# The last chunk's first memory product placed around the last ancestor matmuls, and the last row block added and stored in halves

## The chip, the cores and the metric

The kernel is one program on the 8 cores of one Trainium2 chip. Each core takes one of the 8 batches (4096 rows of 1024 values) and there is no exchange between cores. The metric is the device time, in microseconds, of the slowest core.

## The reference

Per batch there are two layers. The first is a self attention with a distance bias and a binarized feed-forward network. The second, in which the change lies, takes the layer norm of its input and adds two products to the input:

```python
    xn = _layernorm(x, axis=-1)
    x = x + _L1_attn_ref(xn, ...) + _L1_ffn_ref(xn, ...)

# _L1_attn_ref: the memory
    v = v_real.astype(jnp.complex64)               # v_real = x @ Wv.T
    memory_trace = jnp.cumsum(v * rotors[None, :, :], axis=1)
    retrieved = jnp.real(memory_trace * jnp.conj(rotors)[None, :, :])
    return retrieved @ Wo.T

# _L1_ffn_ref: 8 binary trees of depth 7
    logits = x @ W_in.T + b_in
    decisions = (logits > 0)
    acts = jax.nn.silu(logits)
    ...                                            # dmap: 1 at the nodes of the path taken
    masked = acts * jax.lax.stop_gradient(dmap)
    out = masked.reshape(B, WIDTH) @ W_out.T
```

So each output row is the input row, plus (retrieved memory) times Wo, plus (masked tree activations) times W_out.

## The kernel before

Three stages run one after the other on each core: attention, feed-forward, and `stage_fg`, which is the second layer. `stage_fg` goes over 8 chunks q of 512 rows (NCH = 8), and each chunk has 4 row blocks s of 128 rows, so there are 32 row blocks i = 4q + s (NTT = 32). The work of each engine is written out by hand in a program of its own (`pe_prog`, `dve_prog`, `act_prog`, `pool_prog`, `sync_prog`); each engine runs its program strictly in the order written, and semaphores tie the engines together.

TensorE, for one chunk (`pe_prog`):

- `logits(q, p)` makes two tiles of 128 tree nodes by 512 rows in the four PSUM tiles `ps`, 16 matmuls (L1610). There are 8 trees p (TREE_PAR = 8), so 16 tiles (NTILE = 16).
- `ancestors(q, p)` makes, in the two halves of the PSUM tile `pm`, how many decisions on the way to each node agree, 2 matmuls (L1621). It stands one tree behind: after `logits(q, p)` comes `ancestors(q, p - 1)`. Each half of `pm` is free again when DVE has read it.
- `v_tiles(q + 1)` makes the values of the next chunk's memory, 64 matmuls (L1591). `ancestors(q, 7)` stands in the middle of them. The last chunk has no `v_tiles`, so there `ancestors(7, 7)` follows `ancestors(7, 6)` at once.
- Then the output. For each row block s and each half n of 512 output columns, `from_tree` has 16 matmuls (msk by wout, L1626) and `from_memory` 8 (rr by wo, L1633), all 24 in one accumulation group. Even s go to the PSUM tile `po` (2 banks), odd s to `pm` (2 banks). The first `from_tree` of a chunk waits for all 16 masks of it (`dve_msk`).

VectorE (DVE): `tensor_scalar` at L1774 makes the decisions `dec`; `masks(q, p)` at L1759 compares the two halves of `pm` and multiplies by the activations, giving two tiles of `msk`; `rotor` does the memory of the next chunk ahead of time and writes `rr` (L1739); `evict(i)` at L1751 adds the finished row block i (128 x 1024) to the rows of the input in `xo` and raises `dve_ev`. ScalarE (ACT) makes the activations (L1693).

SyncE (SP) stores each finished row block, one DMA of 512 KB (L1544), and loads the next input rows (L1549). At the very end it waits for the last stores on all four `xo` buffers (L1551).

In the last chunk `rotor(7, 3)` was done in chunk 6, ahead of the add of row block 26, so nothing is left of the memory's own work.

Of the kernel before, what the change touches and what calls it, by code (L numbers as in the profile page):

```python
# [18 lines left out]
D = 1024  # L19
T = 4096  # L20
NKT = 8
NTT = 32
NCH = 8
# [5 lines left out]
NTILE = 2 * TREE_PAR  # L29
# [1453 lines left out]
def stage_fg(ctx, xn1_dram, x1_dram, out_dram):  # L1483
# [4 lines left out]
    wv, wo, win, wout, xn = fg["wv"], fg["wo"], fg["win"], fg["wout"], fg["xn"]  # L1488
# [3 lines left out]
    msk, rr, xo = fg["msk"], fg["rr"], fg["xo"]  # L1492

    def sem(name):
        return es.enter_context(nc.semaphore("fg_" + name))
# [4 lines left out]
    po = es.enter_context(nc.psum_tensor("fg_po", [128, 1024], F32))  # L1500
    ps0 = es.enter_context(nc.psum_tensor("fg_ps0", [128, 512], F32))
    ps1 = es.enter_context(nc.psum_tensor("fg_ps1", [128, 512], F32))
    pm = es.enter_context(nc.psum_tensor("fg_pm", [128, 1024], F32))
# [5 lines left out]
    ld_x1 = [sem("ld_x1%d" % b) for b in range(4)]  # L1509
    st_out = [sem("st_out%d" % b) for b in range(4)]  # L1510
    pe_l, pe_m, pe_v, pe_o = sem("pe_l"), sem("pe_m"), sem("pe_v"), sem("pe_o")
    act_s, act_v, act_t = sem("act_s"), sem("act_v"), fg_sem["act_t"]
    dve_dec, dve_msk, dve_ev = sem("dve_dec"), sem("dve_msk"), sem("dve_ev")
    dve_p, dve_q, dve_s, dve_m, dve_r = sem("dve_p"), sem("dve_q"), sem("dve_s"), sem("dve_m"), sem("dve_r")
# [4 lines left out]
    def load_xn(sync, q):  # L1519
        b = q % 2  # L1520
        sync.dma_start_transpose(
            out=xn[:, (1 - b) * NKT * 512:(2 - b) * NKT * 512].rearrange("p (k t) -> p k t", k=NKT),
            in_=xn1_dram[q * 512:(q + 1) * 512, :]).then_inc(ld_xn[b], 16)

    def sync_prog(sync):
        d = ctx.t

        last = NTT - 1
        sync.wait_ge(ff["dve_n"], NTT)
        sync.dma_start(out=xn1_dram[last * 128:(last + 1) * 128, :], in_=ff["xnb"][:, 3 * D:4 * D]).then_inc(ff["st_n"][3], 16)  # L1530
        for i in range(4):
            sync.wait_ge(ff["st_x"][i], 16 * NCH)
            sync.dma_start(out=xo[:, i * D:(i + 1) * D], in_=x1_dram[i * 128:(i + 1) * 128, :]).then_inc(ld_x1[i], 16)

        for q in range(NCH):
            if 1 <= q < NCH - 1:
                sync.wait_ge(pe_l, NTILE * q)
                for b in range(4):
                    sync.wait_ge(ff["st_n"][b], 16 * (q + 2))
                load_xn(sync, q + 1)  # L1540
            for s in range(4):
                i = 4 * q + s
                sync.wait_ge(dve_ev, i + 1)
                sync.dma_start(out=out_dram[i * 128:(i + 1) * 128, :], in_=xo[:, s * D:(s + 1) * D]).then_inc(st_out[s], 16)  # L1544
            if q + 1 < NCH:
                for s in range(4):
                    i = 4 * (q + 1) + s
                    sync.wait_ge(st_out[s], 16 * (q + 1))
                    sync.dma_start(out=xo[:, s * D:(s + 1) * D], in_=x1_dram[i * 128:(i + 1) * 128, :]).then_inc(ld_x1[s], 16)  # L1549
        for s in range(4):  # L1550
            sync.wait_ge(st_out[s], 16 * NCH)  # L1551
    bl.sync(sync_prog)

    def pool_prog(gpsimd):
# [22 lines left out]
    def pe_prog(tensor):  # L1577
        def v_tiles(q, between=None):
            tensor.wait_ge(ld_xn[q % 2], 16 * (q // 2 + 1))
            if q == 0:  # L1580
                tensor.wait_ge(ld_wv, 16)
            x0 = (1 - q % 2) * NKT * 512
            for k in range(NKT):
                if k >= 4:
                    tensor.wait_ge(act_v, 8 * q + k - 3)
                elif q:
                    tensor.wait_ge(act_s, NTILE * (q - 1) + 12 + k + 1)
                elif k == 2:
                    tensor.wait_ge(ff["dve_o"], NTT - 1)
                for c in range(NKT):  # L1590
                    ins = tensor.matmul(ps[k % 4][:], wv[:, c * 1024 + k * 128:c * 1024 + (k + 1) * 128],  # L1591
                                        xn[:, x0 + c * 512:x0 + (c + 1) * 512], start=(c == 0), stop=(c == NKT - 1))
                ins.then_inc(pe_v, 1)
                if k == 1 and between:
                    between()

        v_tiles(0)

        def logits(q, p):
            x0 = (1 - q % 2) * NKT * 512  # L1600
            for half in range(2):
                j = 2 * p + half
                if q == 0 and j % 4 == 0:
                    tensor.wait_ge(ld_win[j // 4], 16)
                if j >= 4:
                    tensor.wait_ge(act_s, NTILE * q + j - 3)
                else:
                    tensor.wait_ge(act_v, 8 * q + 4 + j + 1)
                for c in range(NKT):
                    ins = tensor.matmul(ps[j % 4][:], win[:, c * 2048 + j * 128:c * 2048 + (j + 1) * 128],  # L1610
                                        xn[:, x0 + c * 512:x0 + (c + 1) * 512], start=(c == 0), stop=(c == NKT - 1))
                ins.then_inc(pe_l, 1)

        def ancestors(q, p):
            tensor.wait_ge(dve_dec, 8 * q + p + 1)
            for half in range(2):
                if p:
                    tensor.wait_ge(dve_msk, NTILE * q + 2 * (p - 1) + half + 1)
                elif q:
                    tensor.wait_ge(dve_ev, 4 * q)  # L1620
                tensor.matmul(pm[:, half * 512:(half + 1) * 512], paths[:, half * 128:(half + 1) * 128],  # L1621
                              dec[:, (p % 2) * 512:(p % 2 + 1) * 512], start=True, stop=True).then_inc(pe_m, 1)

        def from_tree(q, s, n):
            for j in range(NTILE):
                tensor.matmul((po if s % 2 == 0 else pm)[:, n * 512:(n + 1) * 512],  # L1626
                              msk[:, j * 512 + s * 128:j * 512 + (s + 1) * 128],
                              wout[:, j * 1024 + n * 512:j * 1024 + (n + 1) * 512], start=(j == 0), stop=False)

        def from_memory(q, s, n):  # L1630
            r0 = (q % 2) * NKT * 512
            for k in range(NKT):
                ins = tensor.matmul((po if s % 2 == 0 else pm)[:, n * 512:(n + 1) * 512],  # L1633
                                    rr[:, r0 + k * 512 + s * 128:r0 + k * 512 + (s + 1) * 128],
                                    wo[:, k * 1024 + n * 512:k * 1024 + (n + 1) * 512], start=False, stop=(k == NKT - 1))
            return ins

        tensor.wait_ge(ld_const, 16 * N_CONST)
        for q in range(NCH):
            logits(q, 0)  # L1640
            for p in range(1, TREE_PAR):
                logits(q, p)
                ancestors(q, p - 1)
            if q + 1 < NCH:
                v_tiles(q + 1, lambda: ancestors(q, TREE_PAR - 1))
            else:
                ancestors(q, TREE_PAR - 1)
            if q == 0:
                tensor.wait_ge(ld_wout, 16)
                tensor.wait_ge(ld_wo, 16)  # L1650
                tensor.wait_ge(ff["dve_o"], NTT)
            tensor.wait_ge(dve_msk, NTILE * (q + 1))
            for s in range(4):
                if q == 0 and s < 2:
                    if s == 0:
                        for n in range(4):
                            from_tree(0, n // 2, n % 2)
                        tensor.wait_ge(dve_r, 4)
                    for n in range(2):
                        ins = from_memory(0, s, n)  # L1660
                else:
                    if 4 * q + s >= 2:
                        tensor.wait_ge(dve_ev, 4 * q + s - 1)
                    for n in range(2):
                        from_tree(q, s, n)
                        if s == 0 and n == 0:
                            tensor.wait_ge(dve_r, 4 * (q + 1))
                        ins = from_memory(q, s, n)
                ins.then_inc(pe_o, 1)
    bl.tensor(pe_prog)  # L1670

    def act_prog(scalar):
# [26 lines left out]
    def dve_prog(vector):  # L1699
# [46 lines left out]

        def evict(i):
            s = i % 4
            vector.wait_ge(pe_o, i + 1)
            vector.wait_ge(ld_x1[s], 16 * (i // 4 + 1))  # L1750
            vector.tensor_add(out=xo[:, s * D:(s + 1) * D], in0=(po if s % 2 == 0 else pm)[:],  # L1751
                              in1=xo[:, s * D:(s + 1) * D]).then_inc(dve_ev, 1)

# [12 lines left out]
        for q in range(NCH):  # L1766
            for p in range(TREE_PAR):
# [5 lines left out]
                j = 2 * p  # L1773
# [81 lines left out]
```

## Time and profile before

| | us |
|---|---|
| median of 3 runs | 2489.23 |
| lowest, highest run | 2485.05, 2850.93 |
| profiled execution, span of the slowest core (core 6) | 2485.8 |
| span of the fastest core in it (core 1) | 2472.4 |
| PE busy in core 6 | 2454.2 |
| DVE busy in core 6 | 1205.8 |
| `stage_fg` store DMAs (`out<-fg_xo`), median to landing | 2.6 |

The table's spans and everything below are of one profiled execution; the runs above were timed without a profile. Times in rows count from the first instruction of the core. A matmul of 512 columns has a duration of 0.38 us in the rows, but matmuls are pipelined: in an unbroken row of them one starts every 0.216 us (8 of them take 1.73 us, 16 take 3.45). A merged row of x8 thus shows 1.89 us, since the last one's end is added. "PEclk" is the granted TensorE clock as a share of 2.4 GHz, so 0.50 is 1.2 GHz.

### The profile page before, as it was taken

To read this page: it belongs to the slowest core of one execution; us is meant where nothing else is said; L and a number is where in the kernel's file an instruction comes from. 1 tells how busy PE (TensorE), PEld (TensorE's weight loads), DVE (VectorE), ACT (ScalarE), POOL (GpSimd) and SP (SyncE) were. 2 spreads that over 40 slices of the span, in tenths; PEclk is the share of its full clock that TensorE was granted. 3 is DMA by queue.
4 is the path that set the end of the run, shared out by engine and by line. 5 is a ranking of instruction groups with operands and counts; after the bars stand their busy time and mean duration, and the time that the engine had idled before them with its cause. 6 is when DMAs were issued, how large, how long until landed. Compare 5 with 4: busy or idle time off the path is not lost.

```text
span 2485.8 us, 33570 instructions; the slowest of 8 cores (2472.4 to 2485.8 us)
## 1 busy us (share of the span) xinstructions
PE 2454.2 (99%) x12292; PEld 1157.6 (47%) x12292; DVE 1205.8 (49%) x1440; ACT 742.3 (30%) x1108; POOL 409.5 (16%) x497
## 2 busy tenths in 40 slices
PE   8999998999999999999999999999999999999998
PEld 5554444444444444444444444444444444444443
DVE  5666656334456338233322112020478875577562
ACT  3455455333333137204242221304122112112210
POOL 1111111223357700000001000000111221121000
PEclk9999999999999999999999999999999999999999
DMA  8899769655556666452419132232822202212210
GB/s 221 196 214 211 177 186 269 192 189 192 187 190 209 186 143 120 91 140 50 121 26 186 47 89 77 60 89 47 168 62 80 85 21 66 85 40 57 74 68 34
DMA packets 128017, 307.32 MB, mean 124 GB/s; under 512 B 41712, under 2 KB 62576, under 8 KB 118640
## 3 DMA queue, kind: packets, MB, share of 16 engines
q1 hardware_dynamic: 89264, 189.30, 23.8%
q0 software_dynamic: 36288, 111.68, 21.7%
q10 hardware_dynamic: 2304, 4.20, 0.6%
q8 instruction: 101, 1.65, 0.3%
q14 instruction: 60, 0.49, 0.1%
HBM read 227.55 MB, written 109.05 MB: 135 GB/s over the span
## 4 chain that ended last, share of the span: by engine, by line
PE 92%; DMA 4%; DVE 1%; issue 1%; ACT 1%; POOL 0%; ACTq 0%; DVEq 0%; SPq 0%; POOLq 0%
PE ff_po L1285 18%; PE at_fe L594 17%; PE ff_ph L1267 17%; PE fg_ps L1610 9%; PE at_fe L558 7%; PE fg_po L1626 4%; PE fg_pm L1626 4%; PE fg_ps L1591 4%; PE at_fe L543 4%; DMA e_h<-at_est 2%; PE fg_pm L1633 2%; PE fg_po L1633 2%; PE fg_pm L1621 1%; DMA at_xt<-x 1%; DMA ff_wst<-w2T 1%
## 5 line engine op out<-in xcount | busy, mean ns | idle before, releaser
L594 PE MATMUL at_fe<-at_fT,at_aT 128*128 128x512 bf16 x2048 | 453.6, 380 | 0.0
L1267 PE MATMUL ff_ph<-ff_xc,ff_sw 128*128 128x512 bf16 x2048 | 443.3, 379 | 2.0 <-ACT ff_hC L1322 2.0
L1285 PE MATMUL ff_po<-ff_sw,ff_hC 128*128 128x512 fp8e4 x2048 | 443.3, 379 | 0.3 <-ACT ff_sw L1314 0.3
L1267 PEld LDWEIGHTS ff_ph<-ff_xc,ff_sw 128*128 128x128 fp8e4 x2048 | 200.3, 98 | 243.8 <-issue 2.6
L1285 PEld LDWEIGHTS ff_po<-ff_sw,ff_hC 128*128 128x128 bf16 x2048 | 200.3, 98 | 242.6 <-issue 1.4
L594 PEld LDWEIGHTS at_fe<-at_fT,at_aT 128*128 128x128 bf16 x2048 | 198.6, 98 | 233.2 <-issue 6.3
L1322 ACT ACTIVATE ff_hC<-ff_ph,ff_b,at_a 128x512 bf16<-128x512 f32 x256 | 198.1, 777 | 258.0 <-PE ff_ph L1267 257.8
L558 PE MATMUL at_fe<-at_fC 128*128 128x512 bf16 (+3 forms) x1152 | 236.8, 361 | 1.9 <-ACT at_fC L731 1.0
L1610 PE MATMUL fg_ps<-fg_xn,fg_win 128*128 128x512 bf16 x1024 | 230.2, 379 | 0.0
L1693 ACT ACTIVATE fg_acts<-fg_ps,fg_binc 128x512 bf16<-128x512 f32 x128 | 86.8, 686 | 444.0 <-DVE fg_dec L1774 437.7
L1465 DVE TENSOR_TENSOR ff_po<-ff_po,ff_a 128x1024 f32<-128x1024 f32 x32 | 39.4, 1232 | 253.0 <-PE ff_po L1285 252.9
L558 PEld LDWEIGHTS at_fe<-at_fC 128*128 128x128 bf16 x1152 | 108.6, 98 | 111.9 <-issue 3.8
L1610 PEld LDWEIGHTS fg_ps<-fg_xn,fg_win 128*128 128x128 bf16 x1024 | 100.2, 98 | 120.8
L1722 DVE TENSOR_TENSOR_SCAN fg_sums<-fg_ones,fg_carry,fg_prod 128x512 f32<-128x512 bf16 x128 | 153.9, 1262 | 1.6 <-POOL fg_carry L1574 1.6
L1220 POOL DMA_DIRECT2D ff_xo<-x x32 | 27.3, 918 | 722.2 <-DMA ff_xo<-x1p_h 722.2
L1402 DVE RECIPROCAL ff_st<-ff_st 128x1 f32<-128x1 f32 x32 | 5.2, 164 | 288.6 <-ACT ff_st L1328 288.6
L720 ACT ACTIVATE at_aT<-at_ein 128x2048 bf16<-128x2048 f32 x36 | 68.8, 1910 | 199.0 <-DVE at_ein L881 199.0
L1759 DVE SCALAR_TENSOR_TENSOR fg_msk<-fg_pm,fg_need,fg_acts 128x512 bf16<-128x512 f32 x128 | 90.1, 746 | 72.8 <-PE fg_pm L1621 68.7
L1568 POOL TENSOR_TENSOR fg_cprod<-fg_sums,fg_rot 128x2 f32<-128x2 f32 x28 | 53.8, 1920 | 422.0 <-DVE fg_sums L1722 422.0
L543 PE MATMUL at_fe<-at_xT,at_wn 128*128 128x512 bf16 x512 | 115.3, 386 | 4.9 <-ACT at_est L648 3.7
L1626 PE MATMUL fg_po<-fg_wout,fg_msk 128*128 128x512 bf16 x512 | 116.9, 382 | 1.4 <-DVE fg_msk L1759 1.2
L648 ACT COPY at_est<-at_fe 128x512 f32<-128x512 f32 (+2 forms) x144 | 77.2, 550 | 131.0 <-PE at_fe L558 94.1
(151 smaller groups left out, 2485.9 us busy)
## 6 DMA issues: line engine op xcount, KB each, us to landing
at_ein<-e_h SPq DMA_DIRECT2D x64, 1024.0 KB, 7.0
e_h<-at_est POOLq DMA_DIRECT2D x72, 512.0 KB, 10.0
at_xt<-x SPq DMA_DIRECT2D x32, 512.0 KB, 7.1
x1p_h<-at_xr POOLq DMA_DIRECT2D x32, 512.0 KB, 5.6
ff_xo<-x1p_h SPq DMA_DIRECT2D x32, 512.0 KB, 5.1
ff_xo<-x POOLq DMA_DIRECT2D x32, 512.0 KB, 5.5
x_h<-ff_xo SPq DMA_DIRECT2D x32, 512.0 KB, 2.9
fg_xo<-x_h SPq DMA_DIRECT2D x32, 512.0 KB, 7.1
```

Source lines behind the costliest of these rows:

```text
L543: ins = tensor.matmul(bank(u), wn[:, o:o + 128], xT[:, k * 512:(k + 1) * 512], start=(k == 0), stop=(k == NKT - 1))
L558: ins = tensor.matmul(bank(u)[:, c:512], fC[:, a * 4096 + k * 512 + r * 128:a * 4096 + k * 512 + (r + 1) * 128], fC[:, q * 4096 + k * 512 ...
L594: ins = tensor.matmul(pfe[i % 2][:, n * 512:(n + 1) * 512], aT[s % 2][:, t * 2048 + b * 512 + r * 128:t * 2048 + b * 512 + (r + 1) * 128], ...
L1267: ins = tensor.matmul(ph[r % 4][:], sw1[:, o:o + 128], xc[:, (1 - q % 2) * 4096 + k * 512:(1 - q % 2) * 4096 + (k + 1) * 512], start=(k == ...
L1285: ins = tensor.matmul(po[i % 2][:, n * 512:(n + 1) * 512], hC(q)[:, j * 512 + s * 128:j * 512 + (s + 1) * 128], sw2[:, j * 1024 + n * 512: ...
L1322: scalar.activation(out=hC(q)[:, j * 512:(j + 1) * 512], in_=ph[r % 4][:], func=AF.Gelu, scale=a1[:, j:j + 1], bias=b1[:, j:j + 1]).then_i ...
L1591: ins = tensor.matmul(ps[k % 4][:], wv[:, c * 1024 + k * 128:c * 1024 + (k + 1) * 128], xn[:, x0 + c * 512:x0 + (c + 1) * 512], start=(c = ...
L1610: ins = tensor.matmul(ps[j % 4][:], win[:, c * 2048 + j * 128:c * 2048 + (j + 1) * 128], xn[:, x0 + c * 512:x0 + (c + 1) * 512], start=(c ...
L1626: tensor.matmul((po if s % 2 == 0 else pm)[:, n * 512:(n + 1) * 512], msk[:, j * 512 + s * 128:j * 512 + (s + 1) * 128], wout[:, j * 1024 ...
L1633: ins = tensor.matmul((po if s % 2 == 0 else pm)[:, n * 512:(n + 1) * 512], rr[:, r0 + k * 512 + s * 128:r0 + k * 512 + (s + 1) * 128], wo ...
L1722: vector.tensor_tensor_scan(out=dst[:, k * 512:(k + 1) * 512], data0=ones[:], data1=src[:, k * 512:(k + 1) * 512], initial=carry[:, col:co ...
L1759: vector.scalar_tensor_tensor(out=msk[:, j * 512:(j + 1) * 512], in0=pm[:, half * 512:(half + 1) * 512], scalar=need[:, half:half + 1], in ...
```

## The change

Two edits, both in the last chunk.

First, TensorE. Row block 28 (s = 0 of the last chunk) gets its two `from_memory` halves first and its two `from_tree` halves later. `from_memory(7, 0, 0)` stands ahead of `ancestors(7, 7)` and `from_memory(7, 0, 1)` behind it; they open the accumulation groups of the two banks of `po`, and the `from_tree` calls close them. Two waits stand ahead of the first: one for the memory (`dve_r` 32) and one for `po` (`dve_ev` 27, the add of row block 26).

Second, the end. Row block 31 is signalled, added and stored by halves of 512 columns: `pe_o` is raised after each half, DVE has two adds of 128 x 512, SP two stores of 256 KB. In every `evict` the wait on the load of the input rows now stands ahead of the wait on TensorE. The last wait of SP counts one more store on the fourth buffer.

```diff
                 i = 4 * q + s
-                sync.wait_ge(dve_ev, i + 1)
-                sync.dma_start(out=out_dram[i * 128:(i + 1) * 128, :], in_=xo[:, s * D:(s + 1) * D]).then_inc(st_out[s], 16)
+                if i < NTT - 1:
+                    sync.wait_ge(dve_ev, i + 1)
+                    sync.dma_start(out=out_dram[i * 128:(i + 1) * 128, :], in_=xo[:, s * D:(s + 1) * D]).then_inc(st_out[s], 16)
+                else:
+                    for n in range(2):
+                        sync.wait_ge(dve_ev, NTT + n)
+                        sync.dma_start(out=out_dram[i * 128:(i + 1) * 128, n * 512:(n + 1) * 512],
+                                       in_=xo[:, s * D + n * 512:s * D + (n + 1) * 512]).then_inc(st_out[s], 16)
...
         for s in range(4):
-            sync.wait_ge(st_out[s], 16 * NCH)
+            sync.wait_ge(st_out[s], 16 * (NCH + (s == 3)))
...
-        def from_tree(q, s, n):
+        def from_tree(q, s, n, first=True):
...
-                              wout[:, j * 1024 + n * 512:j * 1024 + (n + 1) * 512], start=(j == 0), stop=False)
-
-        def from_memory(q, s, n):
+                              wout[:, j * 1024 + n * 512:j * 1024 + (n + 1) * 512],
+                                    start=(first and j == 0), stop=(not first and j == NTILE - 1))
+            return ins
+
+        def from_memory(q, s, n, first=False):
...
-                                    wo[:, k * 1024 + n * 512:k * 1024 + (n + 1) * 512], start=False, stop=(k == NKT - 1))
+                                    wo[:, k * 1024 + n * 512:k * 1024 + (n + 1) * 512],
+                                    start=(first and k == 0), stop=(not first and k == NKT - 1))
...
             else:
+                tensor.wait_ge(dve_r, 4 * (q + 1))
+                tensor.wait_ge(dve_ev, 4 * q - 1)
+                from_memory(q, 0, 0, True)
                 ancestors(q, TREE_PAR - 1)
+                from_memory(q, 0, 1, True)
...
+                elif q == NCH - 1 and s == 0:
+                    for n in range(2):
+                        ins = from_tree(q, s, n, False)
...
                         ins = from_memory(q, s, n)
+                        if 4 * q + s == NTT - 1 and n == 0:
+                            ins.then_inc(pe_o, 1)
                 ins.then_inc(pe_o, 1)
...
         def evict(i):
             s = i % 4
+            vector.wait_ge(ld_x1[s], 16 * (i // 4 + 1))
+            if i == NTT - 1:
+                for n in range(2):
+                    vector.wait_ge(pe_o, NTT + n)
+                    x = xo[:, s * D + n * 512:s * D + (n + 1) * 512]
+                    vector.tensor_add(out=x, in0=pm[:, n * 512:(n + 1) * 512], in1=x).then_inc(dve_ev, 1)
+                return
             vector.wait_ge(pe_o, i + 1)
-            vector.wait_ge(ld_x1[s], 16 * (i // 4 + 1))
```

What stands on TensorE from the last logits to row block 29, before. L1610 is `logits`, L1621 `ancestors`, L1626 `from_tree`, L1633 `from_memory`.

```order
551 L1610 MATMUL fg_ps<-fg_xn,fg_win 128x512 x16
552 L1621 MATMUL fg_pm<-fg_dec,fg_paths 128x512 x4
553 L1626 MATMUL fg_po<-fg_wout,fg_msk 128x512 x16
554 L1633 MATMUL fg_po<-fg_wo,fg_rr 128x512 x8
555 L1626 MATMUL fg_po<-fg_wout,fg_msk 128x512 x16
556 L1633 MATMUL fg_po<-fg_wo,fg_rr 128x512 x8
557 L1626 MATMUL fg_pm<-fg_wout,fg_msk 128x512 x16
```

The same place in the changed kernel, where the same four functions are L1616, L1627, L1632 and L1641.

```order
551 L1616 MATMUL fg_ps<-fg_xn,fg_win 128x512 x16
552 L1627 MATMUL fg_pm<-fg_dec,fg_paths 128x512 x2
553 L1641 MATMUL fg_po<-fg_wo,fg_rr 128x512 x8
554 L1627 MATMUL fg_pm<-fg_dec,fg_paths 128x512 x2
555 L1641 MATMUL fg_po<-fg_wo,fg_rr 128x512 x8
556 L1632 MATMUL fg_po<-fg_wout,fg_msk 128x512 x32
557 L1632 MATMUL fg_pm<-fg_wout,fg_msk 128x512 x16
```

Sixteen `from_memory` matmuls moved from behind the masks to before them, eight on each side of the last two ancestor matmuls. The number of matmuls is the same.

What stands on VectorE at the end, before (L1774 decisions, L1759 masks, L1751 the adds of row blocks 28 to 31):

```order
1178 L1774 TENSOR_SCALAR fg_dec<-fg_ps,fg_binc 128x512
1179 L1759 SCALAR_TENSOR_TENSOR fg_msk<-fg_pm,fg_need,fg_acts 128x512 x4
1180 L1751 TENSOR_TENSOR fg_xo<-fg_po,fg_xo 128x1024
1181 L1751 TENSOR_TENSOR fg_xo<-fg_pm,fg_xo 128x1024
1182 L1751 TENSOR_TENSOR fg_xo<-fg_po,fg_xo 128x1024
1183 L1751 TENSOR_TENSOR fg_xo<-fg_pm,fg_xo 128x1024
```

And in the changed kernel:

```order
1178 L1798 TENSOR_SCALAR fg_dec<-fg_ps,fg_binc 128x512
1179 L1783 SCALAR_TENSOR_TENSOR fg_msk<-fg_pm,fg_need,fg_acts 128x512 x4
1180 L1775 TENSOR_TENSOR fg_xo<-fg_po,fg_xo 128x1024
1181 L1775 TENSOR_TENSOR fg_xo<-fg_pm,fg_xo 128x1024
1182 L1775 TENSOR_TENSOR fg_xo<-fg_po,fg_xo 128x1024
1183 L1772 TENSOR_TENSOR fg_xo<-fg_pm,fg_xo 128x512 x2
```

The order of the masks and adds is unchanged; only the last add has become two of half the width.

## Rows read from the trace of the kernel before

**Rows 1.** The page: engines busy (PE and DVE), and the chain's shares
```profile
PE 2454.2 (99%) x12292; PEld 1157.6 (47%) x12292; DVE 1205.8 (49%) x1440; ACT 742.3 (30%) x1108; POOL 409.5 (16%) x497
PE 92%; DMA 4%; DVE 1%; issue 1%; ACT 1%; POOL 0%; ACTq 0%; DVEq 0%; SPq 0%; POOLq 0%
```

**Rows 2.** The cores' spans and clocks: the two longest
```profile
core 2: 2483.6 us, clock 0.996
...
core 6: 2485.8 us, clock 0.996
```

**Rows 3.** Chain in order of time, core 6, last chunk: start, length, what
```profile
2435.86 0.55 DVE fg_msk L1759
...
2436.53 0.75 DVE fg_msk L1759
...
2437.53 4.99 PE fg_po L1626 x16
...
2444.25 3.45 PE fg_po L1626 x16
2447.70 1.73 PE fg_po L1633 x8
```

**Rows 4.** Timeline of PE, core 6, same stretch: start, length, [idle before <-releaser]
```profile
2433.86 0.59 PE L1621 MATMUL fg_pm<-fg_dec,fg_paths 128*128 128x512 bf16 x2
2435.31 0.38 PE L1621 MATMUL fg_pm<-fg_dec,fg_paths 128*128 128x512 bf16 x1 [0.86 <-DVE fg_msk L1759]
2435.97 0.38 PE L1621 MATMUL fg_pm<-fg_dec,fg_paths 128*128 128x512 bf16 x1 [0.28 <-DVE fg_msk L1759]
```

**Rows 5.** Windows, core 6: stretch, length, busy by engine, PEclk, DMA share, GB/s
```profile
2435.00:2436.00 1.00, 0.41 (x2) 0.15 (x2) 0.96 (x3) 0.00 (x0) 0.00 (x0) 1.00 0.00 0
...
2437.50:2440.00 2.50, 2.47 (x6) 0.89 (x7) 0.00 (x0) 0.00 (x0) 0.00 (x0) 0.50 0.03 7
...
2442.50:2445.00 2.50, 2.50 (x14) 1.13 (x12) 0.00 (x0) 0.00 (x0) 0.00 (x0) 1.00 0.00 0
```

**Rows 6.** Timeline of PE, first tree product of the last chunk: core 0, then core 2
```profile
2432.35 5.30 PE L1626 MATMUL fg_po<-fg_wout,fg_msk 128*128 128x512 bf16 x16 [1.18 <-DVE fg_msk L1759]
...
2436.70 3.61 PE L1626 MATMUL fg_po<-fg_wout,fg_msk 128*128 128x512 bf16 x16 [1.18 <-DVE fg_msk L1759]
```

**Rows 7.** Timeline of DVE, core 6: last memory tile, then the add of block 26
```profile
2392.84 0.69 DVE L1739 TENSOR_TENSOR fg_rr<-fg_prod 128x1024 bf16<-128x1024 bf16 x1 [0.17 <-DVE fg_prod L1734]
2393.62 1.23 DVE L1751 TENSOR_TENSOR fg_xo<-fg_po,fg_xo 128x1024 f32<-128x1024 f32 x1
```

**Rows 8.** Chain, the end of core 6: start, length, what
```profile
2480.52 0.03 issue
...
2480.62 0.02 DVEq L1750
...
2480.68 1.22 DVE fg_xo L1751
```

**Rows 9.** Transfers of core 6, 2480 to 2490, in 40 slices; the last store
```profile
GB/s 0 0 0 0 0 0 0 0 0 0 0 360 377 410 377 426 131 16 0 33 0 0 0 0 0 0 0 0 0 0 0 0 0 0 0 0 0 0 0 0
...
out<-fg_xo SPq DMA_DIRECT2D x1, 512.0 KB, 3.6
```

**Rows 10.** Lines L1544 (512 KB stores), then L1180 (256 KB stores of the feed-forward stage)
```profile
L1544 SPq DMA_DIRECT2D out<-fg_xo x32: 332/335/347, 1862.8 to 2482.0; - x32
...
DMA to landing us min/median/max: 2.6/2.6/4.7
...
L1180 SPq DMA_DIRECT2D xn_h<-ff_xnb x31: 371/385/1468, 1043.9 to 1789.8; - x31
...
DMA to landing us min/median/max: 2.5/3.3/11.1
```

**Rows 11.** DVE groups by shape: an add of two f32 tiles of 128x512
```profile
L823 DVE TENSOR_TENSOR at_cm<-at_cm,at_est 128x512 f32<-128x512 f32 x49 | 33.9, 692 | 5.5 <-DVE at_cm L820 0.5
```

More of the change, by code:

```diff
@@ L1622, in ancestors @@
                               dec[:, (p % 2) * 512:(p % 2 + 1) * 512], start=True, stop=True).then_inc(pe_m, 1)
-        def from_tree(q, s, n):
+        def from_tree(q, s, n, first=True):
             for j in range(NTILE):
-                tensor.matmul((po if s % 2 == 0 else pm)[:, n * 512:(n + 1) * 512],
+                ins = tensor.matmul((po if s % 2 == 0 else pm)[:, n * 512:(n + 1) * 512],
                               msk[:, j * 512 + s * 128:j * 512 + (s + 1) * 128],
-                              wout[:, j * 1024 + n * 512:j * 1024 + (n + 1) * 512], start=(j == 0), stop=False)
-        def from_memory(q, s, n):
+                              wout[:, j * 1024 + n * 512:j * 1024 + (n + 1) * 512],
+                                    start=(first and j == 0), stop=(not first and j == NTILE - 1))
+            return ins
+        def from_memory(q, s, n, first=False):
             r0 = (q % 2) * NKT * 512
```

## The prediction

> **What bounds the kernel now.** I read the page first: TensorE is busy 99% of the span and holds 92% of the chain that ended last [rows 1]. So time is only won where TensorE stands still, where it runs slowly, or behind its last matmul. Then the list of cores: core 6 is the last at 2485.8 us, core 2 next at 2483.6 [rows 2]; more than 2.2 us is won only if it is won on both. Then the chain and TensorE's timeline over the last chunk of core 6, since both edits lie there.
>
> The reader is to see four things in them. (a) Behind the last logits TensorE starts two ancestor matmuls at 2433.86 and could go on at 2434.29 (two starts of 0.216 us), but the next one starts at 2435.31, the next at 2435.97 [rows 4], and the tree product only at 2437.53 [rows 3]. Each waits for a mask: the last two masks start at 2435.86 and 2436.53 [rows 3]. From 2434.29 to 2437.53 are 3.24 us, with two matmuls (0.43) in them. (b) The first 16 tree matmuls then take 4.99 us, where the next 16 take 3.45 [rows 3]. The granted clock explains it: 1.00 from 2435 to 2436, 0.50 from 2437.5 to 2440, 1.00 again from 2442.5, so TensorE fell to 1.2 GHz after its standstill and came back after some work [rows 5]. (c) This fall is not on every core: core 0 has 5.30 us for the same 16, core 2 has 3.61, which is the full pace with the pipeline's filling (0.16) in it [rows 6]. (d) After the last matmul (2480.52) come 0.16 us of two waits, an add of 1.22, and a store with 3.6 us to its landing [rows 8, 9], 5.3 us in all to the span's end.
>
> **Edit 1, the memory product around the ancestors.** The 16 moved matmuls are 2 x 1.73 = 3.46 us [rows 3]. They do not wait: the last tile of the memory was finished at 2393.53 and the add that frees `po` at 2394.85, some 39 us before 2434.29 [rows 7].
>
> - The first eight run from 2434.29 to 2436.02. The ancestor matmul behind them in TensorE's queue starts at 2436.02 in place of 2435.31, 0.71 late. Queued on it are mask 14, mask 15, and the tree product.
> - Mask 14 starts 0.55 behind its ancestor matmul (2435.31 to 2435.86), so at 2436.57; mask 15 another 0.67 later, as before, at 2437.24 (its own ancestor, at 2436.24, is ready by 2436.79). The tree product started 1.00 behind mask 15's start (2436.53 to 2437.53), so it starts at 2438.24 [rows 3, 4].
> - The second eight fill 2436.45 to 2438.18. TensorE idles 0.06 us.
> - The tree product is now 32 matmuls in one row. At full clock these are 3.61 + 3.45 = 7.06 us, so row block 29 starts at 2445.30. Before, it started at 2449.43 (2447.70 + 1.73). Gain **4.13 us**: 3.46 out of the path, less 0.71 of later masks, plus 4.99 - 3.61 = 1.38 of clock.
>
> The clock term is the uncertain one. I count it in full because the standstill behind which the clock fell is gone: TensorE now has 0.06 us of idle time where it had 2.8. Its bounds are a fall that stays (gain 2.75) and the 5.30 of core 0 (1.69 of clock, gain 4.44) [rows 6].
>
> The row shows a fall behind 3.24 us with little work on core 6 and none on core 2 [rows 5, 6]. The Trainium skill, in "TensorE: Matmul & The Clock Gate", Part 1, says that the slow clock is the default, that sustained activity releases it, and that the number of slow matmuls differs between executions of one kernel. By that rule the 1.38 us is saved on a core that would have fallen and is nothing on one that would not; the sum for the latter is 2.75 in place of 4.13.
>
> **Edit 2, the end in halves.** The first half of row block 31 is ready 24 matmuls before the end (3.45 + 1.73 = 5.18 us); its add and its store lie beside those matmuls. It reads the first bank of `pm` while TensorE writes the second. Its store lands about 3.4 us after it is ready (0.1 + 0.7 + 2.6), ahead of the second one's issue. What stays behind the last matmul:
>
> - One wait in place of two between TensorE and the add: 0.07 less [rows 8].
> - An add of 128x512. The nearest row is an add of two f32 tiles of that size, 0.69 us [rows 11]; against 1.22 this is 0.53 less. The bounds are 0.47 (a mask of 128x512 that reads PSUM takes 0.75 [rows 3]) and 0.61 (half of 1.22).
> - A store of 256 KB. The 512 KB of the last store moved in about 1.3 us [rows 9], so half would save 0.65. Against it, the 256 KB stores of the feed-forward stage, which have the same 2 KB pieces as these, landed at best in 2.5 us, against 2.6 for 512 KB [rows 10], a saving of 0.1. But they stand right behind a 512 KB store on the same queue and wait for its data; this one comes alone. I take 0.6, bounds 0.1 and 0.65.
>
> Sum of edit 2: **1.20 us**, bounds 0.64 and 1.33. The swapped waits in the other 31 adds cost nothing, as TensorE never waits for DVE there by more than before: the load had landed long since.
>
> **Sum.** 4.13 + 1.20 = 5.33 us off a span of 2485.8: 2480.5. Core 2 gets 2.75 + 1.20 = 3.95 and ends at 2479.7, so core 6 stays last. The median of the three runs, 2489.23, lies 3.4 us over the profiled span, and the lowest run (2485.05) 0.8 under it. From the median the sum gives 2483.9; from 2487.1, midway between the two lower runs, 2481.8. I put **2482.5 us**.
>
> **The rivals.**
>
> *The clock gives nothing* (0.20). The last core is one without a fall, or a fall moves to another place in the last chunk. For it: core 2 had none, and it was only 2.2 us from being last [rows 2, 6]. Against it: on core 6, the last one, the fall is plain. The gain is 2.75 + 1.20 = 3.95: 2483.9.
>
> *It is not to be seen* (0.17). The gain is real but smaller than the spread between executions (the two lower runs are 4.2 us apart), or the later masks eat more: were the ancestors as late as the moved eight are long (1.73) and the clock not won, edit 1 would leave 3.46 - 1.73 = 1.73. Together with the smallest end (0.64) 2.4 us: 2485 to 2489.
>
> *Slower* (0.03). The moved matmuls stand ahead of the ancestors in a queue that is strictly in order, so were `rr` or `po` late, TensorE would stand there and the masks with it. Each us by which they come after 2434.29 costs one; from 5.3 us on, ready at 2439.6 or later, the kernel is slower than before; a lateness of 10 us would give 2487. Against it stand 39 us of slack [rows 7]. In the same place: halving a store pays its fixed part twice. If the second store's landing waited for the first one's as a whole, 2.6 us would come on top of the end. The first one is out 5.18 us sooner, so this needs a first landing of over 5.2 us after its data are ready; the 32 stores' longest is 4.7 [rows 10].
>
> For that fixed part the Trainium skill, "DMA: Bandwidth & Descriptors", section "Anatomy of one DMA — SWDGE (gpsimd) path", gives some 2.0 us per transfer beside bytes over 436 GB/s. By it a 512 KB store would be an estimated 3.2 us against the 2.6 measured, and a half of it alone 2.6; it speaks against halving a store where both halves lie on the path, which here the first doesn't.
>
> **How the numbers follow.** My forecast (both edits at full worth, clock included) has 0.60, the rivals 0.20, 0.17 and 0.03. The forecast's own range is 2480 to 2486. The range for 8 in 10: below, 2485.05 less the upper bounds (4.44 + 1.33 = 5.8) is 2479.3, and 1.5 lower for a lucky draw gives 2477.5; above it reaches into the third case, to 2488.5. 2% is 50 us, ten times all that is moved, and about what a measurement of this kernel can tell from no change. So faster by over 2% has 0.01, within 2% 0.98, slower 0.01.
>
> **What would show it.** In the profile after: TensorE's row of eight `fg_po<-fg_wo` matmuls right behind the last logits' ancestors, without idle time; the last two ancestor matmuls together, where they were 0.66 apart; mask 15 some 0.7 later relative to the last logits; 32 tree matmuls in 7.06 us at a granted clock of 1.00 on all cores; from the last matmul to the span's end 4.1 us in place of 5.3, with a 128x512 add of 0.69 and a landing near 3.0 in place of 3.6. Wrong would be: idle time before the moved eight; a granted clock of 0.50 anywhere in the last chunk; a last store that still takes 3.6.

## The result and the profile after

Over 13 runs each, taken in turns, the kernel before has a median of 2489.23 us (2483.65 to 2886.51) and the changed one 2484.01 us (2477.76 to 2844.57). In some executions of either kernel the cores of one die run at a lower granted clock and the time is longer, and the ratio leaves these out: it is **0.9979, 95% interval [0.9969, 0.9988]**, 5.2 us less, between 3.0 and 7.7. The forecast was 5.33 us and 2482.5 us.

The profiled execution of the changed kernel has its slowest core at 2481.9 us, against 2485.8. From the list of cores, the two longest:

```profile
core 0: 2479.4 us, clock 0.996
...
core 4: 2481.9 us, clock 0.997
```

The cores are no longer in the same order as before, so spans are not compared one by one. What can be compared to the hundredth of a microsecond is the same stretch of the program. First the timeline of TensorE on core 4, the stretch of [rows 4] (start, length; L1616 logits, L1627 ancestors, L1641 memory, L1632 tree):

```profile
2435.93 0.59 PE L1627 MATMUL fg_pm<-fg_dec,fg_paths 128*128 128x512 bf16 x2
2436.36 1.89 PE L1641 MATMUL fg_po<-fg_wo,fg_rr 128*128 128x512 bf16 x8
2438.09 0.59 PE L1627 MATMUL fg_pm<-fg_dec,fg_paths 128*128 128x512 bf16 x2
2438.52 1.89 PE L1641 MATMUL fg_po<-fg_wo,fg_rr 128*128 128x512 bf16 x8
2440.24 7.07 PE L1632 MATMUL fg_po<-fg_wout,fg_msk 128*128 128x512 bf16 x32
2447.15 1.03 PE L1632 MATMUL fg_pm<-fg_wout,fg_msk 128*128 128x512 bf16 x4
```

No row carries an idle time. The moved eight start where the ancestors end, the last two ancestors stand together, and the tree product follows 4.31 us behind the start of the first ancestor pair, without a gap. Row block 29 starts 11.22 us behind it (2447.15 - 2435.93). All eight cores show 11.22 or 11.23. In the kernel before it was 15.40 on core 6, from 2433.86 [rows 4] to this row of its timeline:

```profile
2449.26 3.62 PE L1626 MATMUL fg_pm<-fg_wout,fg_msk 128*128 128x512 bf16 x16
```

The windows of the same core show the clock, which in [rows 5] went through 0.50 (PEclk is the third number from the right):

```profile
2438.00:2440.40 2.40, 2.40 (x13) 1.05 (x11) 1.41 (x2) 0.00 (x0) 0.00 (x0) 1.00 0.00 0
2440.40:2442.90 2.50, 2.50 (x14) 1.13 (x12) 0.00 (x0) 0.00 (x0) 0.00 (x0) 1.00 0.00 0
```

Then the end, as the chain has it (answers to [rows 8]):

```profile
2478.41 0.03 issue
2478.43 0.02 DVEq L1770
2478.46 0.40 issue
2478.85 0.69 DVE fg_xo L1772
```

One wait (DVEq) where there were two, and an add of 0.69 in place of 1.22, as forecast. But between the wait and the add lie 0.40 us in which DVE waited for nothing that the trace shows; before it was 0.04. The transfers of 2478 to 2482 in 40 slices of 0.1 us, the queues' counts and the last store (answers to [rows 9]):

```profile
GB/s 0 0 0 0 0 0 0 0 0 0 0 0 0 0 0 0 0 0 82 0 0 0 0 0 164 348 389 471 348 369 348 185 0 0 0 0 0 0 0 0
q14 instruction: 1, 0.01, 0.5%
out<-fg_xo SPq DMA_DIRECT2D x1, 256.0 KB, 2.0
```

The store of half the size lands in 2.0 us, not in the forecast 3.0. The lone 82 ahead of the store is the transfer on q14, the instruction queue: an engine fetched a block of its program there. It starts 0.95 us behind the start of the add, so the add did not wait for these bytes. From the last matmul to the span's end are 3.49 us (2481.9 - 2478.41), against 5.28. The traces thus show 15.40 - 11.22 = 4.18 and 5.28 - 3.49 = 1.79, together 5.97 us, for a core whose clock fell before. The sum can be checked in one piece, from the start of the last logits' ancestors to the span's end: the changed kernel takes 45.99 to 46.08 us on all eight cores, the kernel before 50.59 to 50.61 on the three cores without a fall and 51.98 to 52.30 on the five with one. That is 4.5 to 6.3 us less, and the 5.2 us of the timing agree with it.

### The profile page after: what moved, and what is told of

Its sections match the earlier page's. It is cut to its first block, busy times and chain, and to the rows that moved or that the text cites. A ratio compares the mean times of both kernels' runs of the same rounds, so it can differ in the third digit from the quotient of the medians.

```text
span 2481.9 us, 33574 instructions; the slowest of 8 cores (2467.2 to 2481.9 us)
## 1 busy us (share of the span) xinstructions
PE 2451.3 (99%) x12292; PEld 1157.3 (47%) x12292; DVE 1206.3 (49%) x1441; ACT 742.3 (30%) x1108; POOL 409.1 (16%) x497
## 4 chain that ended last, share of the span: by engine, by line
PE 92%; DMA 5%; DVE 1%; issue 1%; ACT 1%; POOL 0%; ACTq 0%; SPq 0%; DVEq 0%; POOLq 0%
PE ff_po L1285 18%; PE at_fe L594 17%; PE ff_ph L1267 17%; PE fg_ps L1616 9%; PE at_fe L558 7%; PE fg_po L1632 4%; PE fg_pm L1632 4%; PE fg_ps L1597 4%; PE at_fe L543 4%; DMA e_h<-at_est 2%; PE fg_pm L1641 2%; PE fg_po L1641 2%; PE fg_pm L1627 1%; DMA at_xt<-x 1%; DMA ff_wst<-w2T 1%
## 5 line engine op out<-in xcount | busy, mean ns | idle before, releaser
L1616 PE MATMUL fg_ps<-fg_xn,fg_win 128*128 128x512 bf16 x1024 | 230.2, 379 | 0.0
L1616 PEld LDWEIGHTS fg_ps<-fg_xn,fg_win 128*128 128x128 bf16 x1024 | 100.2, 98 | 120.8
L1632 PE MATMUL fg_po<-fg_wout,fg_msk 128*128 128x512 bf16 x512 | 115.4, 379 | 0.2 <-DVE fg_xo L1775 0.2
```

## The experiments

The runs come from several chips. On the one of e3, e4 and the first run of e7 the kernel before took 2521.91 us; ratios are always to the kernel before on the same chip.

**Each edit alone.** e1 is the changed kernel with the halves taken back, the swapped waits in the adds too (cut to the main lines):

```diff
-                else:
-                    for n in range(2):
-                        sync.wait_ge(dve_ev, NTT + n)
...
-                        if 4 * q + s == NTT - 1 and n == 0:
-                            ins.then_inc(pe_o, 1)
```

> Edit 1 alone: the memory product of row block 28 around the last ancestors, the end as in the kernel before. Theory (tree product starts right behind the moved matmuls, no fall of the clock on any core): from the start of the last logits' ancestors to the start of row block 29 are 11.2 us on all cores where they were 15.4 (with a fall) or 14.0 (without); behind the last matmul 5.3 us as before; 2.8 us (a core without a fall) to 4.4 us off the total, ratio near 0.9985. Rival (the clock term is chance, the gain is only the moved work): the granted clock still falls to 0.50 on some of the eight cores in the last chunk, ratio near 0.9989.

Measured: ratio 0.9985 [0.9975, 0.9995], 3.7 us less. From the ancestors to row block 29 11.22 or 11.23 us on all eight cores, clock 1.00 on all; behind the last matmul 5.32 to 5.37 us. The theory holds: no core's clock fell.

e2 is the opposite, the changed kernel with TensorE's old order:

```diff
-                from_memory(q, 0, 0, True)
                 ancestors(q, TREE_PAR - 1)
-                from_memory(q, 0, 1, True)
...
-                elif q == NCH - 1 and s == 0:
-                    for n in range(2):
-                        ins = from_tree(q, s, n, False)
```

> Edit 2 alone: the last row block added and stored in halves, TensorE's order as before. Theory: last matmul to the span's end 3.5 us, as in the changed kernel, against 5.3 before; the standstill of 3.24 us ahead of the tree product is back, and with it a fall of the clock to 0.50 on some of the eight cores (five of eight before). 1.8 us off, ratio near 0.9993. Rival (the end's gain depends on edit 1): 4.1 us or more at the end.

Measured: ratio 0.9994 [0.9985, 1.0004], 1.5 us less, which the timing alone does not tell from none. The trace does: 3.50 to 3.62 us behind the last matmul on all cores. The standstill is back, and the fall on four cores of eight. TensorE's timeline, first tree product, core 0 and then core 4 of this one execution:

```profile
2426.26 3.61 PE L1632 MATMUL fg_po<-fg_wout,fg_msk 128*128 128x512 bf16 x16 [1.18 <-DVE fg_msk L1776]
...
2434.40 5.30 PE L1632 MATMUL fg_po<-fg_wout,fg_msk 128*128 128x512 bf16 x16 [1.18 <-DVE fg_msk L1776]
```

The same wait of 1.18 us stands ahead of both; one core pays 1.69 us of clock for the standstill and the other nothing. The traces show that the two edits are independent: edit 1 gives its 11.22 us with the old end (e1), edit 2 its 3.5 us with the old order (e2). The timed gains, 3.7 and 1.5, add up to 5.2 as well, but each is uncertain by 2.5 us.

**Filling the gap without moving work.** e5 adds 16 memory matmuls around the ancestors to the kernel before and lets the tree product write over their result, so it computes 16 matmuls more than needed.

```diff
             else:
+                tensor.wait_ge(dve_r, 4 * (q + 1))
+                tensor.wait_ge(dve_ev, 4 * q - 1)
+                from_memory(q, 0, 0, True)
                 ancestors(q, TREE_PAR - 1)
+                from_memory(q, 0, 1, True)
```

> The kernel before with 16 extra memory matmuls around the last two ancestor matmuls, whose result is written over; nothing is taken out of the work behind the masks. It prices the fill apart from the moved work. Theory (TensorE kept busy keeps its clock; the masks are late by the fill): no fall on any core, the tree product starts 0.7 us later than before, the first 16 tree matmuls take 3.6 us on every core; from the ancestors to row block 29 some 14.7 us on all cores, so 0.7 less than before where there was a fall, 0.7 more where not; total within 1 us of before. Rival (the fall comes whatever fills the gap): some cores still show 0.50 and 5.0 to 5.3 us for the first 16.

TensorE's timeline on core 0, from the last matmul of the fill on:

```profile
2445.31 1.89 PE L1635 MATMUL fg_po<-fg_wo,fg_rr 128*128 128x512 bf16 x8
2447.10 3.61 PE L1626 MATMUL fg_po<-fg_wout,fg_msk 128*128 128x512 bf16 x16
2450.55 1.89 PE L1635 MATMUL fg_po<-fg_wo,fg_rr 128*128 128x512 bf16 x8
```

The tree product starts 4.38 us behind the ancestors' start, where it was 3.67: the 0.71 us of later masks that the prediction worked out. No core fell, and 14.73 or 14.74 us lie between the ancestors and row block 29 on all eight. So the three terms of edit 1 are measured apart: fill costs 0.71, a fall costs 1.4 to 1.7, and 14.73 - 11.22 = 3.51 are the moved 3.46 and the 0.06 or 0.07 by which e5's tree product starts later than the changed kernel's (4.38 against 4.31). The expectation for the total, within 1 us of before, missed: the ratio is 1.0014 [1.0000, 1.0027], 3.5 us more, where these terms allow at most 0.7 more. The interval just reaches down to no change. In the profiled execution the excess lies ahead of the place that e5 changes: core 0, the slowest at 2494.0, starts the last logits' ancestors at 2442.72, where the slowest core before had 2433.86. Whether that holds for the other executions, and why, is not known.

**The order around the ancestors.** e6 is the changed kernel with both moved halves behind:

```diff
-                from_memory(q, 0, 0, True)
                 ancestors(q, TREE_PAR - 1)
+                from_memory(q, 0, 0, True)
                 from_memory(q, 0, 1, True)
```

> The changed kernel with both moved halves behind the last ancestor matmuls, none ahead. Theory (the eight ahead fill a wait that TensorE has anyway, and the masks' delay of 0.7 us is covered by the eight behind): the ancestors wait for the masks again (0.86 + 0.28 us idle), then 3.46 us of memory matmuls hide the last masks, tree product 1.45 us later than in the changed kernel; from the ancestors to row block 29 some 12.6 us against 11.2. Rival (the delay of the masks costs more than the wait it fills): 11.2 us or less, and the changed kernel's order is worse than this one.

TensorE's timeline on core 4:

```profile
2430.98 0.59 PE L1627 MATMUL fg_pm<-fg_dec,fg_paths 128*128 128x512 bf16 x2
2432.44 0.38 PE L1627 MATMUL fg_pm<-fg_dec,fg_paths 128*128 128x512 bf16 x1 [0.86 <-DVE fg_msk L1783]
2433.09 0.38 PE L1627 MATMUL fg_pm<-fg_dec,fg_paths 128*128 128x512 bf16 x1 [0.28 <-DVE fg_msk L1783]
2433.31 3.61 PE L1641 MATMUL fg_po<-fg_wo,fg_rr 128*128 128x512 bf16 x16
2436.76 7.07 PE L1632 MATMUL fg_po<-fg_wout,fg_msk 128*128 128x512 bf16 x32
```

12.68 us in place of 11.22 on the way to row block 29, as expected (12.6): the two waits for the masks are not filled. That the masks' delay costs nothing when eight matmuls stand behind it, the changed kernel itself shows: its tree product starts 4.31 us behind the ancestors' start, which is what 20 matmuls at 0.216 take. Ratio 0.9986 [0.9976, 0.9997]. No core's clock fell here either, though two short waits are left.

**Who holds up the end?** Two things were not in the prediction: the 0.40 us ahead of the last add, and a store that saved 1.6 us instead of 0.6. In the kernel before, the last store took 3.6 us on every core while the median of all is 2.6 [rows 9, 10]. My first theory was SyncE, which issues the store. e3 shifts its program by four waits that are long fulfilled:

```diff
                 i = 4 * q + s
+                if i == NTT - 1:
+                    for _ in range(4):
+                        sync.wait_ge(st_out[0], 16 * q)
                 sync.wait_ge(dve_ev, i + 1)
```

> The kernel before with four waits of SP that are long fulfilled, ahead of its wait for the last add. Only SP's instructions are shifted. Theory (the last 512 KB store is no slower than the others; SP itself stands for 1.0 us behind it, for an instruction fetch that falls there by position, and the shift moves it ahead of the store): the last store lands in 2.6 us in place of 3.6, the end behind the last matmul is 4.3 us in place of 5.3, ratio near 0.9996. Rival (the last store of the kernel is slow by itself): 3.6 us again, no change.

Measured: landing 3.6 on all cores, 5.29 to 5.36 behind the last matmul, ratio 1.0002 [0.9993, 1.0011]. This theory fell. e4 then shifts DVE in the changed kernel by one wait:

```diff
                 for n in range(2):
+                    if n:
+                        vector.wait_ge(ld_x1[s], 16 * (i // 4 + 1))
                     vector.wait_ge(pe_o, NTT + n)
```

> The changed kernel with one more fulfilled wait on DVE between the two half adds, ahead of the wait on TensorE. In the changed kernel 0.44 us pass from the last matmul to the second half add, where all other adds have 0.11 to 0.16. Theory (a matter of the position of DVE's instructions, as on SP): the 0.4 goes back to about 0.1, or moves to another place. Rival (a second add on the same tile costs this by itself): 0.44 us again.

The chain of core 6:

```profile
2508.81 0.03 issue
2508.84 0.02 DVEq L1772
2508.86 0.04 issue
2508.90 0.69 DVE fg_xo L1774
```

The 0.40 became 0.04, and no transfer on q14 stands in the last 6 us; on all eight cores it now starts 4.8 us ahead of the last store's issue, while DVE waits for TensorE. The end is 3.12 to 3.23 us long: 0.35 less than in the changed kernel, for one instruction more. (Ratio 0.9982 [0.9971, 0.9994].) So it was a place in DVE's program. That made a new theory of the slow store: in the kernel before, DVE is two instructions shorter at its end (one wait and one add), so it would come to the same place behind its last add, beside the store. e8 and e9 test it in the kernel before, with six and with two waits:

```diff
             s = i % 4
+            if i == NTT - 1:
+                for _ in range(6):
+                    vector.wait_ge(ld_x1[s], 16 * (i // 4 + 1))
             vector.wait_ge(pe_o, i + 1)
```

> The kernel before with six fulfilled waits on DVE ahead of its last add's wait on TensorE; no work changes. One more wait on DVE took the 0.4 us gap and the instruction fetch beside the last store out of the changed kernel, and four more waits on SP changed nothing. Theory (the slow last store, 3.6 us against 2.6 for the others, is held up by an instruction fetch of DVE that crosses a block of its program behind the last add; shifted by six, DVE crosses it long before): no instruction transfer after the last matmul, landing 2.6 us, gap ahead of the add 0.16, the end 4.3 us in place of 5.3. Rival (the last 512 KB store is slow by itself, and the halves gained by their size): 3.6 us and 5.3 again.

> The same with two waits in place of six, so that DVE's last add stands at the place in DVE's program where the second half add of the changed kernel stands. Theory (block boundary right ahead of that place): the gap ahead of the add is 0.4 us longer (0.56), the fetch falls ahead of the store or at its start, landing 2.6 us, the end 4.7 us. Rival (the gap belongs to the second of two half adds): gap 0.16.

Transfers of e8's core 5 from 2481 to 2487 (slices of 0.15 us), its queues and its last store:

```profile
GB/s 0 0 0 0 0 0 0 0 0 0 0 0 0 0 0 0 0 0 0 328 410 437 382 410 328 437 382 328 55 0 0 0 0 0 0 0 0 0 0 0
...
q1 hardware_dynamic: 144, 0.52, 21.7%
issues: line engine op xcount, KB each, median us to landing
out<-fg_xo SPq DMA_DIRECT2D x1, 512.0 KB, 2.6
```

For comparison the kernel before, core 6, 2482 to 2486 (slices of 0.1 us):

```profile
GB/s 0 0 0 0 0 0 0 0 492 410 369 369 410 410 410 369 410 532 328 369 287 41 0 0 41 0 0 41 0 41 0 0 0 0 0 0 0 0 0 0
...
q14 instruction: 1, 0.01, 0.5%
```

Before, single pieces trail for 0.8 us behind the body of the store; with six waits more on DVE they are gone, and the transfer on the instruction queue too. The two are not the same thing. Narrower stretches of the kernel before, first 2483.7 to 2483.9, then 2484.3 to 2485.0, show which is which:

```profile
q14 instruction: 1, 0.01, 9.7%
...
q1 hardware_dynamic: 3, 0.01, 5.6%
```

The fetch lies inside the body of the store, and the pieces that trail are the store's own. The packet records of the trace put the fetch (8 KB) at 2483.80 to 2484.11. A 4 KB piece of the store starts as it ends, at 2484.10, and takes 0.37 us where 0.16 is usual; the next ones start at 2484.45, 2484.76 and 2484.91. The store ends with 16 writes of 4 bytes, and its semaphore counts to 16: 15 of them start by 2484.24, and the last at 2485.07. So one of the 16 DMA engines took the fetch in between its share of the store and closed 0.8 us behind the other 15. All eight cores of the kernel before, and of e1, e3 and e5, show the same, within 0.1 us; in e8 all 16 close by 2.30 us behind the issue. (The records do not name the DMA engine; that it is one and the same is read from the times.)

With the six waits the landing is 2.6 on all eight cores, and the end 4.36 to 4.43 us where there were 5.3. With two waits more (e9) the landing is 2.6 as well, and the chain of core 0 shows where the cost went:

```profile
2480.31 0.02 DVEq L1753
2480.33 0.40 issue
2480.73 1.23 DVE fg_xo L1754
```

That is the changed kernel's 0.40, in the kernel before, ahead of an add of full width: it has nothing to do with halves. The end is 4.73 to 4.80. The timings (0.9993 [0.9982, 1.0005] for e8, 0.9996 [0.9984, 1.0008] for e9) are too wide for an effect of 0.04%; the eight cores of each trace are not. What stays open is what fills the 0.40: the fetch itself starts only 0.63 to 0.97 us behind the start of the late add, on all cores of the changed kernel, e2, e6 and e9. Nor is it shown why the pieces behind the fetch are slower than others.

**A shorter end.** e7 takes the last row block in pieces of 512, 256 and 256 columns. Adds and stores follow the pieces, and the third goes to a PSUM tile of its own (`ps0`), which is free by then:

```diff
+    PIECES = ((0, 512), (512, 768), (768, 1024))
...
+                elif q == NCH - 1 and s == 3:
+                    tensor.wait_ge(dve_ev, 4 * q + s - 1)
+                    r0 = (q % 2) * NKT * 512
+                    for c0, c1 in PIECES:
+                        for j in range(NTILE):
+                            tensor.matmul((ps0[:, 0:256] if c0 == 768 else pm[:, c0:c1]), ...
```

> The changed kernel with the last row block in three pieces of 512, 256 and 256 columns, the last one in a PSUM tile of its own. Theory (behind the last matmul stand a fixed part and a part that goes with the columns): TensorE's time for the 48 matmuls of 256 columns equals that of 24 of 512 within 0.2 us; the last add takes 0.42 us in place of 0.69, the last store of 128 KB lands in 1.7 us in place of 2.0; 0.5 us off the changed kernel. Rival (matmuls of 256 columns lose more than that, as each needs its own weight load of 0.1 us): TensorE 0.5 us or more longer, no gain or a loss.

Measured: ratio 0.9982 [0.9973, 0.9991]. Then once more beside the unaltered changed kernel on one chip:

> The changed kernel unaltered, beside the three-piece kernel on one chip. Theory: 2.8 to 4.4 us of edit 1 and 1.8 of edit 2 off the kernel before, ratio near 0.998; 3.5 us behind the last matmul.

> The three-piece kernel unaltered, beside the changed kernel on one chip. Theory: 2.6 us behind the last matmul against 3.5, TensorE 0.06 us longer, so 0.85 us under the changed kernel, ratio to it 0.9997; the interval of such a comparison is wider than that, so only the traces can show it. Rival: a loss that the records of TensorE do not show, ratio above 1.

Ratios to the kernel before: 0.9982 [0.9971, 0.9992] for the changed kernel and **0.9966 [0.9953, 0.9979]** for the three pieces, the lowest ratio of all, though its first run gave 0.9982. The chain of the latter, core 0:

```profile
2471.55 1.75 PE fg_pm L1683 x16
2473.30 0.87 PE fg_pm L1686 x8
2474.17 1.75 PE fg_ps L1683 x16
2475.92 0.89 PE fg_ps L1686 x8
2476.80 0.03 issue
2476.83 0.02 DVEq L1781
2476.85 0.04 issue
2476.90 0.42 DVE fg_xo L1783
```

48 matmuls of 256 columns take 5.25 us (2471.55 to 2476.80) where 24 of 512 take 5.18; TensorE's time from row block 29 to its end grows by 0.06 us. The last add takes 0.42, the last store 1.7 (1.9 at most). The gap of 0.40 is no longer ahead of the last add. DVE's timeline on the same core has it ahead of the second one:

```profile
2474.63 0.42 DVE L1783 TENSOR_TENSOR fg_xo<-fg_pm,fg_xo 128x256 f32<-128x256 f32 x1 [2.28 <-PE fg_pm L1686]
```

It starts 0.46 behind the end of its matmuls (2474.17), while TensorE works on the third piece, so it costs nothing there. 2.54 to 2.80 us are left behind the last matmul: 0.9 less than in the changed kernel, of which 0.35 is the gap and 0.6 the smaller add and store, near the expected 0.5. By the timing it would be a further 0.16% (4 us) of gain, which is more than the traces account for, but the two intervals overlap, so no gain over the changed kernel is shown by it; the 0.9 us is shown by the traces alone.

The ends of all kernels, from the traces of all eight cores (gap: from the last matmul to the last add):

| | gap | last add | landing | end behind the last matmul |
|---|---|---|---|---|
| before, e1, e3, e5 | 0.16 | 1.22 | 3.6 | 5.27 to 5.37 |
| e9 | 0.52 | 1.23 | 2.6 | 4.73 to 4.80 |
| e8 | 0.16 | 1.23 | 2.6 | 4.36 to 4.43 |
| changed, e2, e6 | 0.45 | 0.69 | 2.0 | 3.46 to 3.62 |
| e4 | 0.09 | 0.69 | 2.0 | 3.12 to 3.23 |
| e7 | 0.09 | 0.42 | 1.7 | 2.54 to 2.80 |

## Why the prediction was right, and where not

**Edit 1.** Forecast 4.13 us, measured in the trace 4.18. Its steps: the moved eight don't wait (right, no idle time ahead of them); the ancestor matmul and the masks are 0.71 later (right: the tree product at 4.38 against 3.67 in e5); the second eight hide that (right, no idle time behind them); the tree product in 7.06 (7.07). One small step was off: 0.06 us of idle time was forecast and there is none. The forecast took over the full 1.00 us from the last mask's start to the tree product. In the kernel before and in e5 two waits of TensorE stand in it, 0.11 us apart, for the masks and for `po`; in the changed kernel the one for `po` stands ahead of the moved eight, and the tree product starts at 4.31 in place of 4.38.

**The clock term.** It was counted in full, 1.38, and this was the uncertain one. Over the kernels that keep the standstill (before, e2, e3, e8, e9: 40 cores) the clock fell on 23, at a price of 1.4 to 1.7 us. Over those that fill it wholly or for the greater part (changed, e1, e4, e5, e6, e7 twice: 56 cores) it fell on none. Fill alone is enough (e5), so it is the standstill and not the moved work that decides. The Trainium skill says in "TensorE: Matmul & The Clock Gate", Part 1, that the slow clock is the default and activity releases it, and that how many matmuls are slow differs from one execution to the next. The traces agree: the first 16 tree matmuls take 3.61 us on the cores without a fall and 4.99 to 5.30 on those with one, and core 0 fell in the kernel before but not in e2. The rival *the clock gives nothing* described the cores that did not fall; since the time is that of the slowest of eight cores and more than half of them fell, it was the less likely for the core that counts.

**Edit 2** is where a step failed. Forecast 1.20 us with an upper bound of 1.33, measured 1.79, beyond the bound. The term that was mis-sized is the store: "I take 0.6, bounds 0.1 and 0.65", and it was 1.6. The size part was right (2.6 to 2.0 is 0.6, e8 against e4). The other 1.0 us was in [rows 9] all the time: 3.6 to the landing where the median of its line is 2.6. I took the 3.6 as the store's own, though of the 31 others on core 6 only the first took longer (4.7) and the rest landed in 3.0 or less. It came from an instruction fetch that the edit shifted by accident, so this part of the gain is luck. The wait term had the wrong sign: 0.07 less was forecast, 0.28 more measured, as the same shift put 0.35 us ahead of the last add; e4, without it, shows the 0.07. The add (0.53) was right. Without any fetch the pair e8 and e4 gives about 1.2 us (4.39 to 3.17), so the forecast's sum would have held for the halves as such.

**The total** of 5.33 is nearer to the timed 5.2 than its parts deserve, and this is luck too: the traces give 4.18 + 1.79 = 5.97 for a core that fell and 2.80 + 1.79 = 4.59 for one that didn't, and the timing's interval of 3.0 to 7.7 holds both. The rival *slower* had no ground: the operands were ready, and the first half's store was out of the way, landing in 2.0 us with 5.2 to spare.

## What to carry to other kernels

Where the last engine waits for a chain of short steps, put work of its own that is ready on both sides of what starts the chain: the part ahead fills a wait that exists anyway, and the part behind hides the delay that the first one causes. On TensorE it can also keep the clock: here that was 1.4 to 1.7 us on the cores that would have fallen, and nothing on the others. At the very end of a kernel, cut the last piece small and read every step against its own median: a last store that is 1 us slower than the median of its line may have been held up by something else, and adding one instruction on another engine may move that.

## What the runs showed of the hardware that was not expected

The fetch of an engine's program can cost time at the tail, in two ways. At one fixed place in DVE's program an instruction waited 0.40 us in place of 0.04 behind its fulfilled wait (changed kernel, e2, e6, e9: all 8 cores each), and an 8 KB transfer on the instruction queue followed, 0.63 to 0.97 us behind the start of that instruction. When that place fell behind DVE's last add, the same transfer ran inside the last store, one DMA engine closed its share 0.8 us late, and the store landed in 3.6 us in place of 2.6 (before, e1, e3, e5: all 8 cores each). Shifting DVE by one instruction (e4) or six (e8) moved the transfer to where it cost nothing; shifting SyncE by four (e3) did nothing, so the block is DVE's, though the queue's record does not name the engine. The Trainium skill, "Runtime: NRT & Kernel Launch", section "Instruction fetch mechanics", says that the sequencer fetches the next block of the program by a DMA queue of its own while it executes the current one, and that crossing into the next block costs one step on that queue, mostly hidden. The traces agree where other work covers it: in e7 the same place stands beside the third piece's matmuls and costs nothing. At the end of the kernel nothing hides it, and the measured cost is 0.35 us ahead of the last add, or 1.0 us at the last store.
